# Starting the attention work of a graph layer's first edge stage four chunks sooner

## What was changed

Eight offsets of the first edge stage are 4 smaller: the load of a tile's inputs, its values and keys on TensorE, squares and roots on ScalarE, sums and scaled keys on VectorE, and the dots on TensorE. The order of the steps in each list stays, as do the end of the GAT layer and the second edge stage. The first tile's values are now in turn 0, where they were in turn 4; the last tile's dots are in turn 99, where they were in turn 103.

```diff
@@ SyncE
-rounds = chunks(sp, ..., (0, load), (-1, load_codes), (1, load_x, True), head=SLOTS)
+rounds = chunks(sp, ..., (0, load), (-1, load_codes), (-3, load_x, True), head=SLOTS)
@@ VectorE
-... (1, edge_scale), (6, keys, True), (-1, one_hot), (2, own_terms), (3, gain), (5, denominators, True), (5, sums, True))
+... (1, edge_scale), (2, keys, True), (-1, one_hot), (2, own_terms), (3, gain), (5, denominators, True), (1, sums, True))
@@ ScalarE
-chunks(act, ..., (9, store, True), (6, roots, True), (1, exps), (6, divide, True), (5, squares, True), (7, relu, True), (8, copies, True))
+chunks(act, ..., (9, store, True), (2, roots, True), (1, exps), (6, divide, True), (1, squares, True), (7, relu, True), (8, copies, True))
@@ TensorE
-chunks(pe, ..., (7, fin_turn, True), (7, dots, True), (8, project, True),
-       (1, after_logits), (5, keys, True), (4, values, True), (1, after_placed(2)))
+chunks(pe, ..., (7, fin_turn, True), (3, dots, True), (8, project, True),
+       (1, after_logits), (1, keys, True), (0, values, True), (1, after_placed(2)))
```

More of the change, by code:

```diff
@@ L959, in load_x @@
                     sp.dma_start(xnT[b], xnT_d[ds(i, 1), :, :].rearrange("o p f -> (o p) f")).then_inc(s[f"xn_in{b}"], 16)
-                rounds = chunks(sp, new_pass(sp), next_load, (0, load), (-1, load_codes), (1, load_x, True), head=SLOTS)
+                rounds = chunks(sp, new_pass(sp), next_load, (0, load), (-1, load_codes), (-3, load_x, True), head=SLOTS)
             else:
@@ L1116, in _ @@
                 dve.sem_inc(s["ks"], 1)
-                rounds = chunks(dve, both_new(dve), next_pass, (1, edge_logits), (1, placed), (1, edge_scale), (6, keys, True), (-1, one_hot), (2, own_terms), (3, gain), (5, denominators, True), (5, sums, True))
+                rounds = chunks(dve, both_new(dve), next_pass, (1, edge_logits), (1, placed), (1, edge_scale), (2, keys, True), (-1, one_hot), (2, own_terms), (3, gain), (5, denominators, True), (1, sums, True))
                 hold(dve, s["dots"], rounds * NT + SLOTS, s["tick"])
@@ L1230, in _ @@
                 act.wait_ge(s["constants"], 32)
-                chunks(act, new_dest(act), nothing, (9, store, True), (6, roots, True), (1, exps), (6, divide, True), (5, squares, True), (7, relu, True), (8, copies, True))
+                chunks(act, new_dest(act), nothing, (9, store, True), (2, roots, True), (1, exps), (6, divide, True), (1, squares, True), (7, relu, True), (8, copies, True))
             else:
@@ L1353, in _ @@
                 pe.sem_inc(s["projected"], 1)
-                chunks(pe, nothing, nothing, (1, targets), (2, add), (7, fin_turn, True), (7, dots, True), (8, project, True),
-                       (1, after_logits), (5, keys, True), (4, values, True), (1, after_placed(2)))
+                chunks(pe, nothing, nothing, (1, targets), (2, add), (7, fin_turn, True), (3, dots, True), (8, project, True),
+                       (1, after_logits), (1, keys, True), (0, values, True), (1, after_placed(2)))
             else:
```

## The program it belongs to

```python
xn = _layernorm(x)
# GAT layer, twice; relu between the two
e = leaky_relu(alpha_s[src] + alpha_d[dst])
ex = exp(e - m[dst]); alpha = ex / segment_sum(ex, dst)[dst]
out = segment_sum(h[src] * alpha, dst)
# attention
q, k, v = split(xn @ Wqkv.T); k, v = inst_norm(k), inst_norm(v)
dots = einsum('bhnd,bhne->bhde', k, v)
out = einsum('bhnd,bhde->bhne', q, dots) / n @ Wout.T + bout
```

## Baseline

| | |
|---|---|
| median of 3 runs | 2831.32 us (2830.65 to 2836.65) |
| profiled execution, its own time | 2835.38 us |
| its span | 2833.8 us |
| TensorE matmul busy | 2213.0 us, 78% |
| VectorE busy | 1833.3 us, 65% |
| GpSimd busy | 1854.4 us, 65% |
| ScalarE busy | 926.9 us, 33% |
| first edge stage, first and last turns | 182 to 191 us and 1159 to 1191 us of the span |

### One profiled run, no edit

How to read it: one execution, slowest core, us unless ns; L and a number is a source line. 1 busy time by engine, 2 the same in 40 slices (tenths; PEclk the granted TensorE clock), 3 DMA queues, 4 the chain that set the end, 5 groups by cost and what they waited for, 6 DMA issues and landing times. The chain is left out here.

```text
span 2833.8 us, 54434 instructions
## 1 busy us (share of the span) xinstructions
PE 2213.0 (78%) x11635; PEld 1734.9 (61%) x11636; DVE 1833.3 (65%) x4388; ACT 926.9 (33%) x2258; POOL 1854.4 (65%) x1934
## 2 busy tenths in 40 slices
PE   1738777777777777758888888888888479999986
PEld 0526555555555555446666666666666269999975
DVE  5658677777777776566666666666666565555546
ACT  0512333333333333302222222222222144444436
POOL 0257777777777777467777777777777126666644
PEclk9969999999999999879999999999999689999998
DMA  3745555555555555265565655565665345555545
GB/s 66 221 134 144 145 147 147 146 148 145 146 145 146 145 146 146 72 214 161 158 159 159 162 155 162 155 162 155 163 159 159 90 129 101 103 101 105 103 79 187
DMA packets 275132, 401.58 MB, mean 142 GB/s; under 512 B 91280, under 2 KB 187943, under 8 KB 275049
## 3 DMA queue, kind: packets, MB, share of 16 engines
q0 software_dynamic: 102496, 253.89, 36.5%
q1 hardware_dynamic: 128037, 100.76, 13.4%
q10 hardware_dynamic: 44532, 46.18, 5.0%
HBM read 346.42 MB, written 54.62 MB: 142 GB/s over the span
## 5 line engine op out<-in xcount | busy, mean ns | idle before, releaser
L983 POOL DMA_INDIRECT gathered<-table,idx x1568 | 1488.3, 949 | 488.4 <-issue 447.6
L1312 PE MATMUL psA_e<-scaled,hotf 128*128 128x260 f32 x3136 | 749.0, 393 | 42.0 <-issue 36.9
L1312 PEld LDWEIGHTS psA_e<-scaled,hotf 128*128 128x128 f32 x3136 | 589.7, 193 | 132.1 <-issue 46.0
L1183 ACT ACTIVATE scaled<-t_e 128x32 f32<-128x32 f32 x196 | 45.0, 230 | 741.1 <-DVE t_e L1045 735.2
L1715 POOL DMA_INDIRECT moe_d<-xscaled,xtarget x113 | 179.3, 1586 | 129.1 <-DVE xtarget L1659 52.3
L1056 DVE TENSOR_TENSOR scaled<-gathered,psDW_e 128x2048 f32<-128x2048 f32 x98 | 223.6, 2282 | 25.6 <-ACT psDW_e L1184 25.6
L1049 DVE TENSOR_TENSOR hotf<-psA_e,code_r 128x1024 f32<-128x1024 f32 x196 | 239.7, 1223 | 0.0
L1056 DVE TENSOR_TENSOR scaled<-gathered,psW_e 128x2048 f32<-128x2048 f32 x98 | 223.6, 2281 | 22.1 <-ACT psW_e L1184 22.1
L1696 PE MATMUL xpsO<-w,hidT 128*128 x904 | 218.4, 385 | 10.5 <-DVE hidT L1648 9.8
L1687 PEld LDWEIGHTS xpsH<-xxT,w1e 128*128 128x128 f32 x1808 | 220.5, 193 | 6.2 <-ACT xxT L1616 0.4
L1687 PE MATMUL xpsH<-xxT,w1e 128*128 128x128 f32 x1808 | 221.2, 276 | 0.0
(11 more groups left out here) (327 smaller groups left out, 3372.5 us busy)
## 6 DMA issues: line engine op xcount, KB each, us to landing
w<-codes_d SPq DMA_DIRECT2D x196, 256.0 KB
gathered<-table,idx POOLq DMA_INDIRECT x1584
w<-in_L_ffn_w ACTq DMA_DIRECT2D x8, 2048.0 KB, 19.0
xb<-in_L_ffn_b SPq DMA_DIRECT2D x113, 128.0 KB, 3.3
table<-acc POOLq DMA_DIRECT2D x49, 130.0 KB, 2.7
table<-acc ACTq DMA_DIRECT2D x49, 130.0 KB, 2.8
xnT_d<-xnT ACTq DMA_DIRECT2D x49, 128.0 KB, 1.9
w<-xnT_d SPq DMA_DIRECT2D x49, 128.0 KB, 3.7
```

The lines of the kernel that those rows point to most:

```text
L983: pool.indirect_dma_start(out=G[:, q, k, :], out_offset=None, in_=table, in_offset=bass.IndirectOffsetOnAxis(ap=idx[:, q, k:k + 1], axis=0 ...
L1183: act.activation(scaled[:, par, :, C:GW], t[:], ACT.Exp).then_inc(s["weights"], 1)
L1312: ins = pe.matmul(psA[:, q, 0:GW], hotf[:, q, k, :], scaled[:, par, k, :], start=(k == 0), stop=(k == KT - 1))
```

## Forecast, written ahead of the run

GpSimd's gathers were taken to pace the first edge stage between its ends, 10 us a chunk. A head loss of 5 us and a tail gain of 8 us summed to -3 us: 2828 us, range 2821 to 2834.

## On the chip

Change in run time: -0.27%.

The kernel takes 2825.06 us (median of 11 runs, 2818.41 to 2830.13) against 2831.8 us before (median of 11, 2829.21 to 2837.21). The ratio is 0.9973, 95% interval 0.9963 to 0.9982: about 7.6 us faster, 5.1 to 10.5 by the interval.

What follows compares the result with a forecast made beforehand.

Steps and rivals of the forecast that it cites:

- Middle turns unchanged: Middle of the first edge stage: same steps in the same order on another tile, so no effect expected.
- Tail gains 8.1 us: After the last chunk: two tiles' relus each wait 4.05 us behind a later tile's squares; the change removes both waits.
- Head loses 5 us: Turns 0 to 4 carry two tiles' attention: chunk 2 scaled 5 to 6 us later, GpSimd stalling about 2.5 us twice.
- VectorE's sums and scaled keys: Head, before chunk 2's scaling: VectorE waits for the first tile's squares, then reads sums and keys, some 2.5 us.
- TensorE's values: Head: values at half clock ahead of the first targets, some 3.7 us for 4 x 616 ns at full clock, partly hidden.
- The two table loads: Head, before chunk 2's scaling: ScalarE loads the root's table and the exponential's again, 1.28 us each.
- The slack: Head: chunk 2's scaling ended at 220.66, the gather needing it began at 224.15, so 3.5 us are free.
- Sum 5 - 8 = -3 us: Whole kernel: 5 us lost at the head and 8 us gained at the tail make -3 us.
- the case called likeliest: Whole kernel: time within 0.2% of before, chance 0.70, against 0.24 for faster and 0.06 for slower.
- The other side: Head: longer chain, TensorE at half clock throughout, GpSimd held 15 us or more, ending near 2838 us; slower had chance 0.06.

## Review

### Why the time was within the forecast range and the terms were not

The main cause: in the kernel before, the attention of the last two tiles (keys, squares, sums, roots, scaled keys) ran interleaved with the end of the GAT layer after the gathers were done, where steps of the one stood behind steps of the other in the engines' lists. With it four chunks sooner only the last tile's dots are left there beside the GAT layer, and from the last gather to the last store's issue it takes 12.37 us for 22.28. At the other end the first tiles' attention now delays the first chunks, and GpSimd, which sets the stage's pace, waits 2.0 us more. Inside the stage the net is 7.7 us in the profiled pair; the timed runs say 7.6 us, 5.1 to 10.5 (ratio 0.9973, 0.9963 to 0.9982).

- *Middle turns unchanged, since all offsets move by an even number.* Right: in this stage no gather after 234.71 us stands idle beyond the usual 0.3 us, before or after the change.
- *Tail gains 8.1 us, because ScalarE's list has the squares of a later tile ahead of the relu, 4.05 us for each of two tiles.* Direction right, size somewhat low (9.9 us), the cause too narrow. With relu listed ahead of squares and all else as before, the relu started 0.04 us after its turn and the tail was 21.97 us: the projection then stood behind TensorE's keys, and divide and copy behind the other tile's root. The list's order at that one place is where the wait shows, not what it costs. Each tile's attention in the drained turns is the cost: with the change halved, two chunks sooner, one such tile was left and the tail was 18.70 us; the turn that still carried a tile's attention kept its wait, and the next tile's, which no longer did, lost it (from the last gather to the store of the third last tile 10.40 us for 9.78, from there to the next tile's store 4.93 us for 7.57).
- *Head loses 5 us: chunk 2 is scaled 5 to 6 us later, and GpSimd stalls 2.5 us twice.* The stalls came at the two chunks named, but the terms were mis-sized: chunk 2 was scaled 3.1 us later, and the two stalls cost 0.45 and 1.54 us.
  - VectorE's sums and scaled keys, put at 2.5 us, took 1.21 and 1.26 us: right.
  - TensorE's values, put at some 3.7 us and partly on the path, took 3.78 us (the forecast is twice the 1.88 us that four such matmuls take together at full clock, not twice 4 x 616 ns, which is 4.9 us). None of it was in front of the first targets: the values ended at 188.87 us, and the targets' operand was ready only at 189.18.
  - The two table loads, put at 1.28 us each, cost next to nothing. The root's result was first read 4 us later, at 201.88 us. The exponential's load held chunk 1's scaling by 0.61 us, and a load that had held chunk 0's by the same 0.61 us was gone.
  - One term was left out: the first tile's inputs are now loaded ahead of the first codes. VectorE's first one-hot, which waits for those codes, started 5.12 us after the first gather for 4.14; with one more tile's inputs ahead of them, six chunks sooner, it was 6.31 us, and with the codes first, two chunks sooner, 3.79.
  - The slack was put at 3.5 us, from the end of a scaling to the gather's start. A gather that had to wait started 0.81 us after the scaling's end, so some 2.7 us were free, and a delay of 3.1 us was enough for a stall.
  - At the next chunk TensorE did stand in the way: the first tile's dots (1.05 us) and the second tile's keys (1.88 us) came ahead of that chunk's targets, which started 44.88 us after the first gather for 39.37.
- *Sum 5 - 8 = -3 us, most likely within 0.2%.* The measured time, 2825.06 us, lies in the range of 2821 to 2834, but the change is -0.27% (-0.18 to -0.37): by its middle the case called likeliest, within 0.2%, was not the one that came. The gain of the tail was put 1.8 us too low and the loss of the head 3 us too high, and both erred to the same side.
- *The other side, GpSimd held at three or four chunks in a row for 15 us or more.* It did not come here, but a longer chain in the head does cost what the tail gains: with the attention six chunks sooner, GpSimd waited 7.93 us at the chunk of the first stall, in one wait and not in three or four, the first gather to the last took 990.79 us for 981.93, and the time was that of before (1.0001, 0.9992 to 1.0010).

The waits of the tail rest on ScalarE running its list in program order. With the attention two chunks sooner a relu was ready at 1168.67 us, when its turn ended, and started at 1172.72, behind squares that waited for TensorE. The Trainium skill, "Perfetto Trace Analysis", section "Tensor Engine Instruction (MATMUL, LD_WEIGHTS)", says "ACT/DVE/GPSIMD are strict FIFO"; the trace agrees for ScalarE.

What stays open: the timed ratios of two and four chunks sooner overlap (0.9979, 0.9970 to 0.9988, and 0.9973), so their order rests on the stage's own rows, 2.5 against 7.7 us. Those 2.5 us are less than the timed gain of two chunks sooner, 5.9 us (3.4 to 8.5). Outside the stage profiles differ by more than that (from the last store's issue to the program's end 1636.1 to 1645.6 us in five profiles), so that 7.7 us in the stage and 7.6 us in the timed runs lie so close is luck. One part of the difference repeats: GpSimd's first wait for VectorE in the second edge stage, whose code is the same in all, was 3.05 us before and 2.86 with relu ahead of squares, but 1.55, 1.53 and 1.53 us with the attention four, two and six chunks sooner. Why is not shown.

### What to carry to other kernels

In a skewed loop that one engine paces, look at both ends: a side task that is hidden in the middle can cost time in the turns that drain (here 9.9 us for two tiles), so give it offsets that finish it with the last paced turn, and stop there, since each turn sooner loads the first turns, where the pacing engine had only some 2.7 us to spare here. When a step waits behind another task's step in one engine's list, follow the chain through the other engines' lists before you reorder that one: here listing relu ahead of squares moved the wait and took 0.3 us off a tail of 22.28.

### What the hardware showed that was not expected

Early work for TensorE brought its clock up sooner. After the change it began at 185.09 us, 4.3 us ahead of the first targets, with 3.78 us of values at a granted clock of 0.50, and the clock over 190 to 200 us was 0.83 for 0.50 before. Over the same window it was 0.93 with the attention six chunks sooner, where TensorE begins as early, and 0.50 with it two chunks sooner and 0.54 with relu listed first, where it does not. Columns of a window: busy time and count of PE, PEld, DVE, ACT and POOL, then granted clock, DMA share, GB/s. After:

```profile
190.00:200.00 10.00, 8.39 (x33) 5.84 (x34) 8.78 (x18) 5.02 (x9) 7.57 (x8) 0.83 0.73 214
```

Before:

```profile
190.00:200.00 10.00, 6.13 (x26) 4.41 (x23) 8.59 (x17) 1.92 (x5) 7.57 (x9) 0.50 0.69 195
```

0.50 is the lower level, 1.2 GHz; 0.83 is a mean of both levels over the window. The add of chunk 0's rows, 16 matmuls, took 3.75 us where it took 6.31. That gain did not reach the scaling of chunk 2: TensorE's next targets waited for VectorE in either case, after 14.93 us of idle time for 12.27.

A table load costs ScalarE its 1.28 us here and nothing beside it. With relu listed ahead of squares one began at 1173.65 us, 0.02 us after the copy ahead of it, and the root that needed it started at 1174.95. The Trainium skill, "ScalarE: Activation LUTs", section "What ACT_TABLE_LOAD costs", has about 1283 ns for the load and about 1380 ns of drain, 2.66 us for a switch. The trace agrees on the load and shows no drain, so here the measurement decides.
